# Norms with routers: exponential, sums and choice at other steps, and the experts' first layers ahead of the first gate rows

**Trace summary.** One profiled execution on the slowest core, in us unless ns is written; L12 is line 12 of the kernel. 1 busy time (PEld: TensorE's weight loads), 2 busy tenths in 40 slices (PEclk: granted clock), 3 DMA queues, 4 the chain that ended last, 5 costly groups with the idle time before them and its releaser, 6 DMA issues. The chain is left out here.

```text
span 2354.2 us, 53162 instructions
## 1 busy us (share of the span) xinstructions
PE 2140.2 (91%) x21579; PEld 1098.4 (47%) x21579; DVE 1734.5 (74%) x2329; ACT 1266.2 (54%) x2409; POOL 289.2 (12%) x455
## 2 busy tenths in 40 slices
PE   4899999999998799988878999997899999999999
PEld 3356666666663233336625666665533333333332
DVE  0377777777774488649986888885688888777777
ACT  1655555555555466663375888886733333333332
POOL 0011111111110022201241111110000000000000
PEclk8899999999999799999999999999899999999999
DMA  8000000000000000000000000000100000000000
GB/s 259 17 2 2 2 2 2 2 2 2 2 2 1 1 1 2 1 1 3 3 1 2 2 2 2 2 2 11 33 5 9 5 9 9 9 5 9 10 5 13
DMA packets 10281, 26.81 MB, mean 11 GB/s; under 512 B 4920, under 2 KB 7992, under 8 KB 9016
## 3 DMA queue, kind: packets, MB, share of 16 engines
q1 hardware_dynamic: 5328, 16.46, 2.0%
q10 hardware_dynamic: 4712, 6.95, 1.2%
HBM read 18.62 MB, written 4.78 MB: 10 GB/s over the span
## 5 line engine op out<-in xcount | busy, mean ns | idle before, releaser
L1448 ACT ACTIVATE e_silu<-banks 128x984 f32<-128x984 f32 (+3 forms) x209 | 207.1, 991 | 426.6 <-PE banks L1386 425.2
L1486 DVE TENSOR_TENSOR e_prod<-banks,e_silu 128x984 f32<-128x984 f32 (+3 forms) x209 | 246.8, 1181 | 120.2 <-ACT e_silu L1448 110.8
L978 DVE TENSOR_TENSOR a_sc<-banks,const 128x1168 f32<-128x1168 f32 x128 | 175.5, 1371 | 149.3 <-PE banks L806 149.3
L1490 DVE TENSOR_TENSOR e_hg<-banks,e_prod 128x984 f32<-128x984 f32 (+3 forms) x209 | 247.0, 1182 | 7.2
L1386 PE MATMUL banks<-normed,e_w 64*128 64x492 f32 (+2 forms) x836 | 229.6, 626 | 0.0
L1411 PE MATMUL banks<-e_hg,e_w 128*64 128x492 f32 (+2 forms) x836 | 218.3, 601 | 0.7 <-DVE e_hg L1490 0.7
L1391 PE MATMUL banks<-normed,e_w 64*128 64x492 f32 (+2 forms) x836 | 208.1, 574 | 0.1
L1881 ACT ACTIVATE s_pr<-s_pr,s_mx 128x128 f32<-128x128 f32 x512 | 156.6, 392 | 17.8 <-DVE s_mx L1942 17.8
L819 PE MATMUL banks<-a_sc,a_xt 128*64 128x292 f32 x1024 | 154.1, 421 | 0.8 <-ACT a_gs L919 0.8
L963 POOL TENSOR_TENSOR a_qn<-a_q,a_di 128x584 f32<-128x584 f32 x64 | 91.5, 1429 | 493.1 <-ACT a_di L913 493.1
L902 ACT ACTIVATE a_relu<-banks 128x584 f32<-128x584 f32 x128 | 84.1, 657 | 105.7 <-PE banks L775 102.7
(11 more groups left out here) (253 smaller groups left out, 4134.5 us busy)
## 6 DMA issues: line engine op xcount, KB each, us to landing
image<-in_x SPq DMA_DIRECT2D x4, 2048.0 KB, 16.5
out_h<-resid SPq DMA_DIRECT2D x18, 246.0 KB, 2.0
resid<-in_txt ACTq DMA_DIRECT2D x1, 4096.0 KB, 18.9
e_w<-in_w SPq DMA_DIRECT2D x4, 340.0 KB, 5.4
w_tok<-in_wtok SPq DMA_DIRECT2D x2, 400.0 KB, 5.1
n_raw_pick<-in_const SPq DMA_DIRECT2D x1, 704.0 KB, 7.9
const<-in_const ACTq DMA_DIRECT2D x1, 701.0 KB
spare<-in_const ACTq DMA_DIRECT2D x1, 521.0 KB
```

Source lines behind the costliest of these rows:

```text
L978: nc.vector.tensor_tensor(sc[:, ring, :, :], psum[:, SCB:SCB + 4, 0:W], table("causal")[:, 0:W].unsqueeze(1).broadcast_to([128, 4, W]), AL ...
L1448: nc.scalar.activation(silu[0:n, :, 0:w], psum[0:n, AB:AB + 2, 0:w], ACT.Silu).then_inc(s["silu"].sem, 1)
L1486: nc.vector.tensor_tensor(prod[0:n, :, 0:w], psum[0:n, BB:BB + 2, 0:w], silu[0:n, :, 0:w], ALU.mult).then_inc(s["product"].sem, 1)
L1490: nc.vector.tensor_tensor(hg[0:n, at % RING, :, 0:w], psum[0:n, SPB:SPB + 2, 0:w], prod[0:n, :, 0:w], ALU.mult).then_inc(s["gated"].sem, 1)
```

**Timings so far.**

| what | value |
|---|---|
| time, median of 3 runs | 2358.92 us (2357.67 to 2359.06) |
| the profiled execution's own time | 2355.97 us |
| span of the profiled execution | 2354.2 us |
| TensorE busy, whole span | 2140.2 us (91%) |
| VectorE busy | 1734.5 us (74%) |
| ScalarE busy | 1266.2 us (54%) |
| GpSimd busy | 289.2 us (12%) |
| mean granted TensorE clock | 0.977 |

**Task.**

```python
def _layernorm(x, axis=-1, eps=1e-05):
    m = jnp.mean(x, axis=axis, keepdims=True)
    v = jnp.var(x, axis=axis, keepdims=True)
    return (x - m) / jnp.sqrt(v + eps)

# _L0_ffn_ref: E, D, H, TOP_K = (6, 64, 64, 2)
rh = jax.nn.relu(features @ router_w1 + router_b1)
expert_logits = jax.nn.softmax(rh @ router_w2 + router_b2, axis=-1)
top_w, top_i = jax.lax.top_k(expert_logits, TOP_K)
routing_weights = jax.nn.softmax(top_w, axis=-1)
h1 = jax.nn.relu(jnp.einsum('bsd,edh->bseh', features, expert_w1) + expert_b1)
h2 = jax.nn.relu(jnp.einsum('bseh,ehf->bsef', h1, expert_w2) + expert_b2)
expert_out = jnp.einsum('bsef,efo->bseo', h2, expert_w3) + expert_b3
sel = jnp.take_along_axis(expert_out, top_i[:, :, :, None], axis=2)
combined = jnp.sum(sel * routing_weights[..., None], axis=2)

# _L1_ffn_ref, after its attention: NE, TOPK = (8, 2), HID = 170
flat = _rmsnorm(x, ln2_w).reshape(-1, Cx)
probs = jax.nn.softmax(flat @ router_w.T, axis=-1)
tp, ti = jax.lax.top_k(probs, TOPK)
tp = tp / (jnp.sum(tp, axis=-1, keepdims=True) + 1e-09)
weights = jnp.sum(tp[..., None] * jax.nn.one_hot(ti, NE, dtype=flat.dtype), axis=1)
for e in range(NE):
    hh = jax.nn.silu(flat @ w1[e].T) * (flat @ w3[e].T)
    out = out + weights[:, e:e + 1] * (hh @ w2[e].T)

h = h + _L0_ffn_ref(_layernorm(h, axis=-1), ...)
```

**Change tried.** In `norm_pass` ScalarE issues a pair's exponential in the step before the one in which VectorE adds it up, and VectorE's sums and choice stand at the end of its step, behind the normed tile and the ReLU. The norm before `experts0` chooses one block of four tiles where it chose one and most of a second; the second block is chosen in the first steps of `experts0`. In the norm with `router=2` the router's layer runs one step later, with two filler matmuls (`keep_busy`) where there were three; the norm with `router=1` gets eight filler matmuls in each of its last steps. In both expert stages the first layer of the first tile is issued ahead of the first gate rows.

```diff
-            LAST = {0: READY, 1: 5, 2: 3}[router]
+            LAST = {0: READY, 1: 5, 2: 4}[router]
...
-                    1: {9 + i: [(0, n) for n in range(3 * i, 3 * i + 3)] for i in range(4)}
-                       | {13: [(0, 12)], 15: [(0, 13), (0, 14), (0, 15)], 16: [(0, 16), (0, 17), (0, 18)]}
-                       | {17 + i: [(1, n) for n in range(3 * i, 3 * i + 3)] for i in range(4)} | {21: [(1, 12)]},
-                    2: {7 + i: [(0, n) for n in range(2 * i, min(2 * i + 2, 19))] for i in range(10)},
+                    1: {10 + i: [(0, n) for n in range(2 * i, 2 * i + 2)] for i in range(6)}
+                       | {16: [(0, 12)], 18: [(0, 13), (0, 14), (0, 15)], 19: [(0, 16), (0, 17), (0, 18)]},
+                    2: {9 + i: [(0, n) for n in range(2 * i, min(2 * i + 2, 19))] for i in range(10)},
...
+                            if router == 1 and 1 not in stages and t >= NT:
+                                pe.wait_ge(s["normed"].sem, s["normed"].at(NT - 3))
+                                keep_busy((NT - 3) % RING, 8)
...
-                            if 2 in stages and router == 2:
-                                keep_busy(0, 3)
-                                pe.wait_ge(s["normed"].sem, s["normed"].at(t - 1))
+                            if 3 in stages and router == 2:
+                                keep_busy(0, 2)
+                                pe.wait_ge(s["normed"].sem, s["normed"].at(t - 2))
...
-                            if routed_done(t + 1 - LAST) and t + 1 - LAST >= BATCH:
-                                exp((t + 1 - LAST) // BATCH - 1)
-                            if router == 1 and t == 14:
+                            if routed_done(t - LAST):
+                                exp((t - LAST) // BATCH)
+                            if router == 1 and t == 17:
                                 choice.exp_gap(act, 0)
...
-                                if m > 0:
-                                    total(m - 1)
-                            if router:
-                                for k, n in PICKS[router].get(t, ()):
-                                    if n == 0:
-                                        dve.wait_ge(s["totaled"].sem, s["totaled"].at(choice.TILES * (k + 1) // BATCH - 1))
-                                    choice.step(dve, k, n)
...
+                            if routed_done(t - 1 - LAST):
+                                total((t - 1 - LAST) // BATCH)
+                            if router:
+                                for k, n in PICKS[router].get(t, ()):
+                                    if n == 0:
+                                        dve.wait_ge(s["totaled"].sem, s["totaled"].at(choice.TILES * (k + 1) // BATCH - 1))
+                                    choice.step(dve, k, n)
                         straight(NT, body, LAST, first=-1, unroll=UNROLL)
...
-                PICKS = {1: [(1, 13), (1, 14)], 2: [(1, 15), (1, 16)], 3: [(1, 17), (1, 18)]}
+                PICKS = {at: [(1, n) for n in range(3 * at, 3 * at + 3)] for at in range(4)}
+                PICKS |= {4: [(1, 12)], 6: [(1, 13), (1, 14), (1, 15)], 7: [(1, 16), (1, 17), (1, 18)]}
                 for k in range(2, choice.BLOCKS):
-                    first_at = 4 + 12 * (k - 2)
+                    first_at = 8 + 12 * (k - 2)
...
-                        gate_rows(0)
                         first(0, 0)
                         for at in range(ALL + LAG):
...
                                 second(*divmod(at, CH), at % 2)
+                            if at == 0:
+                                gate_rows(0)
...
-                        gate_rows(0)
                         for at in range(ALL + LAG):
                             t, c = divmod(at, CH1)
                             if at < ALL:
                                 up(t, c)
+                                if at == 0:
+                                    gate_rows(0)
                                 spread(t, c)
```

More of the change, by code:

```diff
@@ L531, in body @@
                                 mm.then_inc(s["scored"].sem, 1)
-                            if 2 in stages and router == 2:
-                                keep_busy(0, 3)
-                                pe.wait_ge(s["normed"].sem, s["normed"].at(t - 1))
-                                pe.wait_ge(s["logits_out"].sem, s["logits_out"].at(t - 3))
-                                g = wide(t - 1) // 4
+                            if 3 in stages and router == 2:
+                                keep_busy(0, 2)
+                                pe.wait_ge(s["normed"].sem, s["normed"].at(t - 2))
+                                pe.wait_ge(s["logits_out"].sem, s["logits_out"].at(t - 4))
+                                g = wide(t - 2) // 4
                                 for n in range(4):
-                                    mm = nc.tensor.matmul(scores(1 - u)[0:g, n * 2 * E:(n + 1) * 2 * E],
-                                                          keep[:, (t - 1) * W + n * g:(t - 1) * W + n * g + g], w_rt[:, :], start=True, stop=True)
+                                    mm = nc.tensor.matmul(scores(u)[0:g, n * 2 * E:(n + 1) * 2 * E],
+                                                          keep[:, (t - 2) * W + n * g:(t - 2) * W + n * g + g], w_rt[:, :], start=True, stop=True)
                                 mm.then_inc(s["scored"].sem, 1)
@@ L653, in body @@
                                 dve.sem_inc(s["shifted"].sem, 1)
-                                if r > 0:
-                                    total(r - 1)
                             if LAST in stages and group_done(t + 1 - LAST):
@@ L704, in body @@
                                 nc.vector.tensor_tensor(resid[:, cols(t)], resid[:, cols(t)], src[:, cols(t)], ALU.add)
+                            if routed_done(t - 1 - LAST):
[5 more added lines that the diff above has]
+                                    choice.step(dve, k, n)
                         straight(NT, body, LAST, first=-1, unroll=UNROLL)
-                        if router:
-                            total((NT - 1) // BATCH)
+                        for r in (NT - 2, NT - 1):
+                            if routed_done(r):
+                                total(r // BATCH)
         def linear_attention(xn):
@@ L1256, in _ @@
                         nc.scalar.preload_act_table_set(EXP_LN)
-                        gate_out(0)
                         first_out(0, 0, 0)
@@ L1262, in _ @@
                             even_out(*divmod(at, CH), at % 2)
+                            if at == 0:
+                                gate_out(0)
                             if at >= CH and at % CH == 0:
                                 odd_halves(at // CH - 1)
-                            if at == 0:
+                            if at == 5:
                                 choice.exp_gap(act, 1)
-                            if at % 12 == 11 and at // 12 + 2 < choice.BLOCKS:
-                                choice.exp_gap(act, at // 12 + 2)
+                            if at % 12 == 3 and 0 < at // 12 < choice.BLOCKS - 1:
+                                choice.exp_gap(act, at // 12 + 1)
                             if at < ALL - CH and at % CH == 1:
```

**Outcome.** Run time went down by 0.84%.

The changed kernel takes 2339.95 us (median of 5 executions, 2331.67 to 2342.91) against 2358.92 us, a ratio of 0.9916 with a 95% interval of 0.9892 to 0.9940: 19.0 us less. In a later comparison the same kernel took 2334.18 us against 2356.36 us, a ratio of 0.9911 (0.9896 to 0.9926).

What follows compares the result with a forecast made beforehand. TensorE was taken to bound a pair of tiles in the first router norm at 5.49 us. The terms 14 + 2 + 6 + 1.5 - 1 = 22.5 us, off 2358.9 us, gave 2336.5 us, range 2330 to 2347 us.

Steps and rivals of the forecast that it cites:

- The mechanism that was to bring most of it: First router norm: exponential issued a step ahead, sums behind the normed tile, so VectorE's wait should go; 14 us.
- Steady pairs of tiles in that norm: First router norm: six pairs taking 47.7 us instead of 32.9 us lose VectorE's wait for the exponential; 14 us gained.
- The limit that was named: First router norm: TensorE, its rows back to back, bounds a pair of tiles at 5.49 us.
- Fillers and less choosing in the tail of that norm: Tail of the first router norm, filled by half-clock matmuls: filler matmuls and less choosing give back 2 us.
- First layers ahead of the gates: Start of both expert stages: first matmul overlaps the gate rows, gates join later; 3 us each, 6 us in all.
- Second router norm: Second router norm: one filler matmul in three goes, but VectorE's choice bounds half of its tiles; 1.5 us gained.
- The experts take over choice operations: Experts: 13 choice operations of 0.36 us on VectorE, 4.7 us, mostly hidden under TensorE; 1 us lost.

**Why the prediction was right, and where it was not.**

The forecast was 2336.5 us, 22.5 us less than before; measured were 19.0 us less in the main comparison and 22.2 us less in the second. The mechanism that was to bring most of it held; two of the smaller steps did not.

**The main cause is the order of VectorE's work in the first router norm.** VectorE waited, ahead of the normed tile, for an exponential which ScalarE ran behind a ReLU that waited for TensorE in the same step, while TensorE needed the normed tile to get its bank back. With the exponential issued a step earlier and the sums and choice last, and nothing else changed, the kernel took 2336.94 us against 2355.80 us, 18.9 us less, and the stage 65.95 us against 84.54 us. That VectorE had less to choose there was not it: moving the second block's choice alone gave a ratio of 0.9996 (0.9987 to 1.0005) and left 20.5 us of waits for the exponential in place.

**Steady pairs of tiles in that norm, forecast 14 us: right, and a little small.** Six pairs took 31.5 us after, where 47.7 us had been, so 16.2 us. The limit that was named, TensorE's 5.49 us for a pair, was met in four of them; the last two are shorter (4.49 us, and 5.08 us with eight fillers in it), as they hold fewer matmuls that centre later tiles. The gain was not only waiting: TensorE was idle for 11.9 us of the six pairs before and for 0.8 us after, and its own work took 35.8 us before and 30.8 us after, since the mean granted clock there was 0.87 before and 1.00 after. The half clock went with the waits: with the order alone the clock of these pairs was 1.00, with the choice moved alone it was 0.88.

**Fillers and less choosing in the tail of that norm, forecast 2 us: about right.** From the third hidden-layer matmul to the next stage it was 62.4 us before, 43.8 us with the order alone and 41.5 us with the whole change, so fillers and fewer choice operations gave 2.3 us together; which of the two did is not shown. With the order alone the last hidden layer still took 1.84 us at 1.2 GHz; with the fillers it took 1.01 us, and the clock stayed at 2.4 GHz to the end of the norm.

**First layers ahead of the gates, forecast 3 us for each expert stage: borne out in the first, wrong in the second.** The first experts took 206.97 us after and 210.27 us with the choice moved but the old order of layers, 3.3 us less. That is not the order of layers alone: with the fillers in the norm ahead of it TensorE also came back to 2.4 GHz some 7 us after the start, where with the choice moved alone it had taken some 12 us, and no run parts the two. In the second experts it was 653.86 us before and 653.39 us after, only 0.5 us. The step that failed is that what the first matmul gains passes on to the stage. It came 3.3 us earlier (0.05 us after the start where it had been 3.37 us), but the gate rows now stand behind the first layers, so the first matmul that spreads a gate came only 1.4 us earlier (5.37 us after the start where it had been 6.81 us), and the first matmul of the last layer, which needs both, only 0.6 us earlier (12.12 where it had been 12.76 us).

The clock is not what took the gain away: TensorE ran at 1.2 GHz for the first 8 us of this stage before and for the first 9 us after. Nor was it the half clock of the norm ahead: in the second comparison that norm ran at full clock but for its first 6 us and its last 5 us, and the second experts took 653.39 us again. An early return of the clock went with more than the order did. With the former second norm in front it came after 3 us and the stage took 651.09 us, with three fillers in that norm it came after 4 us and the stage took 651.53 us; with the old order of layers and a return after 5 us (the kernel before with VectorE's order alone changed) it took 652.86 us. What sets the time of the return is not shown.

**Second router norm, forecast 1.5 us gained: wrong.** It rested on one filler less and on VectorE's choice bounding half of the tiles. In the second comparison, without the long half clock, the norm took 54.89 us, and 54.79 us with that norm put back in the changed kernel: nothing. TensorE had less to do (43.7 us busy instead of 46.5 us), but VectorE, busy for 9.2 of 10 us in the stretch from 1650 us, set the pace. In the profiled execution of the main comparison it took 62.41 us against 55.90 us, because TensorE fell to 1.2 GHz for 40 us, the last 9 us of them in the experts, and then bounded the tile at 3.94 us where 2.7 us had been. Three of that comparison's five executions lay at 2340 to 2343 us with a mean granted clock of 0.976 or 0.977, and two at 2332 to 2334 us with 0.982 or 0.983. That the other two of the three lost their time in this norm too is inferred from the clock, and not shown: the kernel before, with three fillers, spread from 2351.5 to 2360.6 us at mean clocks of 0.979 to 0.975 as well. With one filler the norm fell to 1.2 GHz as well, near 1660 us, and the kernel took 2337.14 us against 2334.18 us with two fillers on the same chip; with three it took 2334.02 us, in no execution more than 2335.34 us, in another comparison. So one filler is worse than two; that two are worse than three is not shown, and why two sufficed in all executions of one comparison and not in another stays open.

**The experts take over choice operations, forecast 1 us lost: right, as far as single profiles show it.** With that move alone the first experts took 210.27 us against 209.03 us; with the order alone, which leaves that stage as it was, they took 209.60 us.

That the total lay so close is in part luck: misses of opposite sign met. In the profiles of the main comparison the first norm gave 19.7 us where 16 us was counted, against 0.5 us where 3 us was counted for the second experts, and a loss of 6.5 us where the second norm was to gain 1.5 us.

**What to carry to other kernels.**

In an engine that runs its list in order, put what feeds the bottleneck first in each step and what nobody waits for last, and issue the producer of a late operand one step ahead: a wait at the head of a step delays all that stands behind it. Compare the period of a pipeline before and after a part of it starts; 5.49 us against 7 to 11 us showed where to look and what the limit was. When work moves ahead of a wait, follow it to the next step that needs both: the first matmul came 3.3 us earlier, the step that needed the gates too only 0.6 us. A filler matmul that seems only to cost 0.2 us may hold the clock (one filler instead of two cost 3.0 us), so look at the granted clock of the stretch, in more than one execution, before taking it out.

**What the runs showed of the hardware.**

TensorE's clock stayed at 1.2 GHz for about 40 us, from 1654.5 to 1695 us, though its rows filled all 5 us of each stretch from 1655 to 1680 us. Before the fall it had been busy for 4.2 of 5 us. The Trainium skill, "TensorE: Matmul & The Clock Gate", section "What's actually happening", says that the half rate is the default and that activity of TensorE releases it. The start of the second experts agrees: its first layer took 2.01 us at 1686.36 us, and the same four matmuls 0.99 us at 1695.62 us. The stretch from 1655 to 1680 us doesn't: rows back to back, as the profile models them, didn't bring the clock up, and the measurement decides.

The stages between the two experts, whose code is the same in all kernels, took from 634.45 to 638.56 us in the profiled executions. A difference of 2 us between single spans is therefore no evidence; the stage that was edited has to be read by itself.
